# First loads, weight splits and memsets of each stage issued in the stage before it, and eight direct sums in the last attention step

### Which function is being tuned?

```python
# layer 0
q = ln(x, g_sa, b_sa)
q = q + mha(q, q, q, sa_wq, sa_wk, sa_wv, sa_wo)        # self-attention over 2048 keys
q = ln(q, g_qca, b_qca)
q = q + mha(q, ln(ctx, g_kca, b_kca), ln(ctx, g_vca, b_vca), ca_wq, ca_wk, ca_wv, ca_wo)
h = ln(q, g_out, b_out)
x = q + relu(h @ w1.T + b1) @ w2.T + b2                 # 2048 hidden units
# layer 1
o = attention(x @ Wq.T + bq, ctx @ Wk.T + bk, ctx @ Wv.T + bv) @ W_o.T + b_o
out = ln(o + x, ln_gamma, ln_beta)
```

### Which lines change?

Buffers that two neighbouring stages both need are placed so that the earlier stage can fill them: an arena at the top of SBUF lies under the end of `a`, under `b` and under `c`, and other buffers are kept open from `c` to `g`. The first loads of a stage move into the last part of the stage before, behind waits that the place is free. The queries, keys and values of `b`'s first steps are loaded in `a` after the stores of its last even chunk have landed; the weights and rows of `c` in `b`'s steps 28 and 30; the first oT and x of `d` at the start of `c`; the first rows and two quarters of weights of `m` in `d`; the rows and weights of `f` in the last round of `m`; the first two x of `g` at the start of `f`. `b`'s TensorE waits for the memsets of ones only before the first score. `c` and `f` make the low parts of all weights before the keys are copied out. In the MLP's first norm the bias is added to x after the norm's output is made. In the last step of `b`, eight of the 16 key tiles are summed directly on TensorE and the other eight by GpSimd (7 adds).

The diff, cut:

```diff
+class Handed:
...
+    def __init__(self, nc, ctx):
+        PLACES, WORDS = 7, GROUP * CHUNK
+        pad = nc.sbuf_top % 512 // 4
+        ctx.enter_context(nc.sbuf_tensor("handed", [P, PLACES * WORDS + pad], F32, side="right"))
+        start = nc.sbuf_top
+        assert start % 512 == 0
+
+        def at(place, name, shape, dt):
+            return nc.alloc_sbuf_tensor_at(name, shape, dt, offset=start + place * WORDS * 4)
+
+        self.k = at(0, "b_k_stack0", [P, GROUP, SEQ], F32R)
+        self.v = at(4, "b_v0", [P, KT, P], F32)
+        self.q = [at(5 + i, f"b_q_stack{i}", [P, GROUP, CHUNK], F32R) for i in range(2)]
+
+        self.stage = {n: [at(2 * i + j, f"a_{n}T{p}0", [P, KC, CHUNK], F32R) for j, p in enumerate(("hi", "lo"))]
+                      for i, n in enumerate("qk")}
+        self.vst = at(4, "a_v0", [P, TILES, D], F32)
+        self.xin, self.xn = at(5, "a_xin0", [P, TILES, D], F32), at(6, "a_xn0", [P, TILES, D], F32)
+
+        self.w = [at(i, f"c_{n}", [P, KC, D], F32) for i, n in enumerate(("wk", "wv"))]
+        self.raws = [at(2 + i, f"c_raw{i}", [P, KC, D], F32) for i in range(3)]
+        self.rows = at(5, "c_ctx", [CTX, BATCH, D], F32)
+        self.gb = at(6, "c_gb", [CTX, 4, D], F32)
+        self.k_loaded, self.v_loaded = (ctx.enter_context(nc.semaphore(f"{n}_loaded0")) for n in ("k", "v"))
+        self.q_loaded = [ctx.enter_context(nc.semaphore(f"q_loaded{i}")) for i in range(2)]
+
+
...
+                        hand_over()
+
+            def hand_over():
+
+                for n in ("xn", "q", "k", "v"):
+                    sp_alone.wait(sp, stored[0][n].sem, stored[0][n].at(CHUNKS, 0))
+                load_stack(sp, handed.q[0], [d[0:P, 0:CHUNK] for d in (q_hi_d, q_hi_d, q_lo_d)], handed.q_loaded[0])
+                load_stack(sp, handed.k, [d[0:P, 0:SEQ] for d in (k_hi_d, k_lo_d, k_hi_d)], handed.k_loaded)
+                sp.dma_start(handed.v[:], v_d[0:SEQ, 0:P].rearrange("(t p) n -> p t n", p=P)).then_inc(handed.v_loaded, 16)
+                load_stack(sp, handed.q[1], [d[0:P, CHUNK:2 * CHUNK] for d in (q_hi_d, q_hi_d, q_lo_d)],
+                           handed.q_loaded[1])
...
-    DIRECT = (6, 10, 13, 15)
-    ADDED = [kt for kt in range(KT) if kt not in DIRECT]
-    ADDS = len(ADDED) - 1
+    ADDS = KT - 4 - 1
+
+    def direct(s):
+
+        return (6, 10, 13, 15) if s + 1 < ALL_STEPS else (2, 4, 6, 8, 10, 12, 14, 15)
+
...
@@ -574,9 +623,6 @@
                 sp.dma_start(oT_d[(s // STEPS) * P:(s // STEPS + 1) * P, tokens(s)], o_sb[s % 2][:]).then_inc(
                     o_stored[s % 2], 16)
-            load_q(0)
-            load_k(0, 0)
-            load_q(1)
...
                 if s + 1 < ALL_STEPS:
                     send_rows(s + 1)
+                if s == ALL_STEPS - CHUNKS:
+
+                    sp.wait_ge(pv_done, s * KT)
+                    for i in range(2):
+                        context.load_weight(sp, i)
+                    context.weights.load(sp)
+                elif s == ALL_STEPS - 2:
+
+                    sp.wait_ge(pv_done, s * KT)
+                    context.load_rows(sp)
+                    context.load_vectors(sp)
             store_o(ALL_STEPS - 1)
             for i in range(2):
...
         def _(pe):
-            pe.wait_ge(ones_made, len(STREAMS))
...
                     last = pe.matmul(psum[h * DH:(h + 1) * DH, O_BANK, :], vt[b][:, kt, h * DH:(h + 1) * DH],
                                      probs[g % PBUF][:, h, :], start=(kt == 0), stop=(kt == KT - 1))
-                if kt in DIRECT:
-                    if kt == DIRECT[0]:
+                if kt in direct(s):
+                    if kt == direct(s)[0]:
                         past(pe, inv_steps, 3 * s - 2)
                     for h in range(GROUP):
                         last = pe.matmul(psum[h * DH:(h + 1) * DH, L_BANK, :], ones[:],
-                                         probs[g % PBUF][:, h, :], start=(kt == DIRECT[0]), stop=False)
+                                         probs[g % PBUF][:, h, :], start=(kt == direct(s)[0]), stop=False)
                 last.then_inc(pv_done, 1)
             def sum_added(s):
-                pe.wait_ge(adds, (s + 1) * ADDS)
+                pe.wait_ge(adds, s * ADDS + len(added_in(s)) - 1)
...
                 unit(1, u)
+            pe.wait_ge(ones_made, len(STREAMS))
...
-                        act.wait_ge(adds, step * ADDS + max(which, 1))
+                    step, used = divmod(g - PBUF, KT)
+                    if g >= PBUF and used in added_in(step):
+                        act.wait_ge(adds, step * ADDS + max(added_in(step).index(used), 1))
                     for h in range(GROUP):
...
+class ContextInputs:
+
...
+
+    def load_rows(self, sp):
+        sp.dma_start(self.rows, self.sources[0].rearrange("(b n) d -> n b d", b=BATCH)).then_inc(self.loaded, 16)
+
+    def load_vectors(self, sp):
+        if self.norms:
+            for i in range(2):
+                for j in range(2):
+                    load_broadcast(sp, self.gb[i][j], self.norms[i][j], self.vectors_loaded)
+        if self.biases:
+            sp.dma_start(self.vectors[0], self.biases[0]).then_inc(self.vectors_loaded, 16)
+            load_broadcast(sp, self.vectors[1], self.biases[1], self.vectors_loaded)
+
+    def load_weight(self, sp, i):
+        sp.dma_start(self.w[i], self.sources[1 + i].rearrange("(c p) n -> p c n", p=P)).then_inc(self.w_loaded[i], 16)
+
+
+def context_keys(nc, const, name, inputs, keys, values, load_ahead):
...
-        loaded, veps_made, rstd_made = sem("loaded"), sem("veps_made"), sem("rstd_made")
+        veps_made, rstd_made = sem("veps_made"), sem("rstd_made")
         steps, normed, filled, emptied = sem("vector_steps"), sem("normed"), sem("filled"), sem("emptied")
-        LOADS = 1 + (4 if norms else 0) + (2 if biases else 0)
-        w_loaded = [sem(f"{n}_loaded") for n in ("wk", "wv")]
-        raws = [sb(f"raw{i}", [P, KC, D]) for i in range(len(jobs))]
-        weights = Weights(nc, ctx, name, jobs, [a[:] for a in raws])
+        JOBS = len(weights.jobs)
         block = ctx.enter_context(nc.Block())
         @block.sync
         def _(sp):
-            sp.dma_start(rows[:], ctx_d.rearrange("(b n) d -> n b d", b=BATCH)).then_inc(loaded, 16)
...
                     dve.tensor_copy(values[:, b, :], src).then_inc(emptied, 1)
-            for n in range(1, len(jobs)):
-                weights.make_lo(dve, n)
...
+class CrossRooms:
+
+
...
+    def load_first(self, sp):
+        if self.first:
+            self.load_oT(sp, 0)
+            self.load_xin(sp, 0)
+        else:
+            self.load_x(sp, 0)
+        for v, d in zip(self.vec, self.vectors):
+            load_broadcast(sp, v[:], d, self.params)
+        if not self.first:
+            sp.dma_start(self.q_bias[:], self.q_bias_d).then_inc(self.params, 16)
+            self.load_x(sp, 1)
+
...
+                    sp_alone.wait(sp, *read[("turn", h - 2, KC - 1)])
+                    if h == HALVES - 1:
+                        sp.wait_ge(*after)
+                    rooms.load_x(sp, h)
                 elif kind == "load_y":
                     if h > 1:
...
+                    if first and h == 1:
+
+                        sp.wait_ge(stored[0], 16)
+                        after.load_rows(sp)
+                    if first and h == HALVES - 3:
+
+                        sp.wait_ge(oT_lo, HALVES)
+                        sp.wait_ge(*read[("out0", HALVES - 1, TILES - 1)])
+                        after.weights.load(sp, range(2))
...
+
+
+    QUARTERS = [(1, 0), (1, 1), (2, 0), (1, 2), (2, 1), (1, 3), (2, 2), (2, 3)]
+
+    def __init__(self, nc, ctx, x_d, w1_d, w2_d, gain_d, bias_d, raws):
+        def sb(n, shape):
+            return ctx.enter_context(nc.sbuf_tensor(f"m_{n}", shape, F32))
...
+    def load_rows(self, sp):
+        sp.dma_start(self.x0[:], rows_of(self.x_d[0:CHUNK, :])).then_inc(self.loaded0, 16)
+        for v, d in zip((self.gain, self.bias), self.sources):
+            load_broadcast(sp, v[:], d, self.norm_loaded)
+
...
+        gain, bias, b2, x_d = rooms.gain, rooms.bias, sb("b2", [P, D]), rooms.x_d
+        x = [rooms.x0, rooms.raws[1]]
...
-            for v, d in ((gain, gain_d), (bias, bias_d), (b2, b2_d)):
-                load_broadcast(sp, v[:], d, params)
+                    if last and s == 0:
+
+                        context.load_rows(sp)
+                        weights.ready(sp)
+                        context.load_weight(sp, 0)
+                        sp_alone.wait(sp, stored[0].sem, stored[0].at(N, 0))
+                        context.load_weight(sp, 1)
+
+            load_broadcast(sp, b2[:], b2_d, params)
             sp.dma_start(b1[:], b1_d).then_inc(params, 16)
-            weights.load(sp, range(BEFORE_X))
+            weights.load(sp, range(2, BEFORE_X))
             weights.ready(sp, BEFORE_X - 1)
             body(0, False)
             for it in range(1, N - 1):
                 body(it, False)
```

(111 more changed lines are left out.)

176 lines of the change are left out of this document (92 added, 84 removed).

### Where does the old version spend its time?

How to read it: one execution, slowest core, us unless ns; L and a number is a source line. 1 busy time by engine, 2 the same in 40 slices (tenths; PEclk the granted TensorE clock), 3 DMA queues, 4 the chain that set the end, 5 groups by cost and what they waited for, 6 DMA issues and landing times. The chain is left out here.

```text
span 3767.7 us, 53766 instructions
## 1 busy us (share of the span) xinstructions
PE 3536.7 (94%) x21504; PEld 2329.0 (62%) x21504; DVE 2358.2 (63%) x3793; ACT 1733.0 (46%) x3865; POOL 1977.0 (52%) x555
## 2 busy tenths in 40 slices
PE   7997999999999999999999679997999999988997
PEld 6884544444444444444444268885788888866776
DVE  5555877777777777777775257774544333324777
ACT  2110666666666566666666336555211111115665
POOL 0001899999999999999999512222000000002444
PEclk9996999999999999999999789998999999999999
DMA  5654202020020202012000221102200000012211
GB/s 198 220 190 117 62 23 68 21 59 23 15 68 21 68 24 59 21 26 66 12 24 7 73 83 57 68 35 76 79 23 27 35 29 23 12 61 88 68 60 66
DMA packets 115725, 221.96 MB, mean 59 GB/s; under 512 B 5725, under 2 KB 22109, under 8 KB 112402
## 3 DMA queue, kind: packets, MB, share of 16 engines
q1 hardware_dynamic: 110962, 209.59, 18.0%
q10 hardware_dynamic: 4512, 8.91, 0.7%
HBM read 134.08 MB, written 83.89 MB: 58 GB/s over the span
## 5 line engine op out<-in xcount | busy, mean ns | idle before, releaser
L546 POOL TENSOR_TENSOR b_added<-b_added,b_probs 128x2048 f32<-128x2048 f32 x320 | 1466.5, 4583 | 60.9 <-ACT b_probs L712 23.8
L725 DVE TENSOR_REDUCE b_part_max<-b_psum 128x1 f32<-128x512 f32 x2048 | 1253.5, 682 | 388.4 <-PE b_psum L613 383.4
L712 ACT ACTIVATE b_probs<-b_psum 128x512 f32<-128x512 f32 x2048 | 1043.2, 619 | 674.8 <-PE b_psum L628 663.4
L613 PE MATMUL b_psum<-b_k_stack,b_q_stack 96*128 96x512 f32 x2048 | 886.7, 440 | 46.4 <-DMA b_k_stack<-k_hi_scratch 26.9
L628 PE MATMUL b_psum<-b_q_stack,b_k_stack 98*128 98x512 f32 x2048 | 797.2, 408 | 7.0 <-ACT b_probs L712 4.1
L613 PEld LDWEIGHTS b_psum<-b_k_stack,b_q_stack 96*128 96x128 f32 x2048 | 393.9, 192 | 447.9 <-DVE b_part_max L725 192.9
L638 PE MATMUL b_psum<-b_probs,b_v 128*32 128x512 f32 x4096 | 509.2, 604 | 0.0
L628 PEld LDWEIGHTS b_psum<-b_q_stack,b_k_stack 98*128 98x128 f32 x2048 | 387.4, 190 | 166.3 <-ACT b_probs L712 124.3
L1480 ACT ACTIVATE m_relu<-m_psum,m_b 128x512 f32<-128x512 f32 x128 | 88.3, 690 | 543.3 <-PE m_psum L115 537.2
L1393 POOL TENSOR_TENSOR m_rstd<-m_veps,minus_half 128x4 f32<-128x4 f32 x8 | 11.5, 1440 | 565.1 <-DVE m_veps L1508 565.1
L1539 DVE CAST m_hidden_hi<-m_relu 128x512 fp32r<-128x512 f32 x128 | 54.4, 425 | 346.6 <-ACT m_relu L1480 346.6
(11 more groups left out here) (208 smaller groups left out, 5235.6 us busy)
## 6 DMA issues: line engine op xcount, KB each, us to landing
b_q_stack<-q_hi_scratch SPq DMA_DIRECT2D x64, 256.0 KB, 4.4
b_k_stack<-k_hi_scratch SPq DMA_DIRECT2D x16, 1024.0 KB, 13.3
a_xin<-x ACTq DMA_DIRECT2D x8, 1024.0 KB, 9.8
xn_scratch<-a_xn SPq DMA_DIRECT2D x8, 1024.0 KB, 6.3
q_hi_scratch<-a_qThi SPq DMA_DIRECT2D x8, 1024.0 KB, 4.0
q_lo_scratch<-a_qTlo SPq DMA_DIRECT2D x8, 1024.0 KB, 6.2
k_hi_scratch<-a_kThi SPq DMA_DIRECT2D x8, 1024.0 KB, 5.1
k_lo_scratch<-a_kTlo SPq DMA_DIRECT2D x8, 1024.0 KB, 10.8
```

The lines of the kernel that those rows point to most:

```text
L546: pool.tensor_tensor(total, first_term, probs[g % PBUF][:], ALU.add).then_inc(adds, 1)
L613: pe.matmul(psum[:, UNIT_BANKS + n % UB, :], qst[s % QBUF][0:STACK, h, t * P:(t + 1) * P], kst[b][0:STACK, h, c * 512:(c + 1) * 512], star ...
L712: act.activation(probs[g % PBUF][:, h, :], psum[:, SCORE_BANKS + n % SB, :], ACT.Exp, scale=SCALE).then_inc(exped, 1)
L725: dve.tensor_reduce(part_max[s % 2][:, u // CHUNKS, u % CHUNKS:u % CHUNKS + 1], psum[:, UNIT_BANKS + n % UB, :], AX.X, ALU.max).then_inc(u ...
```

### How fast was the old version?

| what | number |
| --- | --- |
| median of 3 runs | 3772.98 us (3770.44 to 3776.72) |
| profiled execution: its time, its span | 3769.47 us, 3767.7 us |
| PE busy / DVE / ACT / POOL | 3536.7 (94%) / 2358.2 (63%) / 1733.0 (46%) / 1977.0 (52%) us |
| mean granted TensorE clock | 0.97 of full |
| last step of `b`, 2050 to 2120 us: POOL busy in each 10 us | 9.71, 9.86, 9.44, 9.71, 9.71, 9.86, 9.71 us |
| the same stretch, ACT busy in each 10 us | 7.09, 4.17, 7.68, 5.40, 5.74, 5.69, 4.41 us |
| exponential, ACT b_probs (64 in a step) | mean 619 ns |
| score product, PE L628 (64 in a step); weighting product, PE L638 (128 in a step) | 797.2 us for 2048; 509.2 us for 4096 |
| POOL memsets of `b`'s stacks | 9.89 us within 310 to 320, 3.88 us within 320 to 330 |
| granted clock, 310 to 380 us; 380 to 390; after 390 us | 0.50; 0.72; 1.00 |
| VectorE in 340 to 370 us | 10.00 us busy of each 10 |

### Did it help?

Faster: a run takes 1.8% less time than it did.

The changed kernel takes 3705.59 us in the median of four runs (3703.32 to 3707.41), the kernel before 3772.6 us in the median of four (3770.44 to 3776.72): a ratio of 0.9818 (95% interval 0.9806 to 0.983), 67.0 us less. The forecast was 96 us less and a range of 3655 to 3702 us. The profiled execution after has a span of 3701.5 us (3767.7 before); TensorE's busy time is 3535.1 us against 3536.7, so nearly all that went is idle time.

What follows compares the result with a forecast made beforehand. With TensorE busy 94% of the span, only edge idle time and stretches paced by another engine could be won: 81 us at six edges, 12 in `b`'s last step, 3 from the clock, together 96; predicted 3678 us, range 3655 to 3702.

Steps and rivals of the forecast that it cites:

- the edge into self-attention: Start of `b`: of TensorE's 26.9 us wait, about 24 us go, with the memsets under units that VectorE paces.
- the last attention step: Last step of `b`, paced by GpSimd: with seven adds for 11 it takes 43 us against some 55; about 12 go.
- into the projection behind the context: Start of `d`, a 19.2 us wait: loads and ScalarE's work order fall away, one high and one low split stay; about 14 go.
- into the MLP: Start of `m`, a 27.6 us wait: the norm of four tiles, about 13 us, stays, so 14 go.
- into the two stages of layer 1: Starts of `f` and `g`: loads go, but low parts of both weights now stand ahead of the keys; 17 of 20.4 go.
- The rival: Moved loads collide with stores and delay keys: all 96 us return, some 10 are added, 3783 us; given little, slower 0.02.
- the load alone: Start of `b`: claimed that TensorE's first wait of 26.9 us there is only the load.
- the DMA queues are mostly idle in it: Tails of stages, here `a`'s: claimed mostly idle DMA queues there, the reason the rival of 3783 us got little chance.
- GpSimd's adds (50.4 us): Last step of `b`: 11 adds of 4.583 us pace it; seven would be 32.1 us.
- the next limit at 43 us: Last step of `b` after the change: estimate from ScalarE's 39.6 us of exponentials and four more direct tiles on TensorE.
- the edge into the context's keys: Start of `c`, a 21.5 us wait: the DMA part of 12.2 us goes, the context's norm of 9.3 stays; 12 go.
- The 3 us for the clock: Behind each idle stretch the clock stands at half; shorter idle stretches give back perhaps 3 us.

### Why was the prediction right in direction and too large in size?

**The main cause.** The kernel became 67.0 us faster (3772.6 to 3705.59 us) because TensorE no longer idles so long at the six edges between stages: by the starts of its products in the two traces, 63.9 of the 66.2 us by which the span fell lie there. Its six first waits fell from 115.6 to 54.0 us while its busy time stayed (3536.7 and 3535.1 us). With the MLP's first loads alone put back where they were, its edge grew by 6.4 us and the kernel took 3713.32 us, 7.7 us more. What holds the gain under the 96 us forecast is in the main two places: the edge into self-attention (11.2 of 24 us) and the last attention step (1 of 12).

**Right: edges give time, and little is taken back.** The edges into the projection behind the context (14 forecast, 14.1 measured), into the MLP (14 and 13.0) and into the two stages of layer 1 (17 together, 8.1 + 9.2 = 17.3) came out as summed. Only the MLP's was tried alone; for the others the sums agree, but their terms were not tested. The rival, loads that collide with stores so that tails grow as much as heads shrink, did not occur as a whole, but it did occur at one edge, the next one.

**Wrong: the edge into self-attention, 24 forecast, 11.2 measured.** Two steps failed. The first, and the smaller, was that the wait of 26.9 us there was "the load alone". Before the change the last product of the projection began at 304.4 us, and the next stage opened only at 310.10 us, after the last store, issued at 305.64 us, had landed. Those 5.7 us don't go with the load, so of the gap of 27.3 us some 21.5 could be won at most, not 24.

The second was that the load fits under the tail of the projection because the DMA queues are mostly idle in it. They were about half used (DMA share 0.43 to 0.48 between 280 and 310 us), and the moved loads filled the rest and more: share 1.02 to 1.05 over the same 30 us. The loads of keys and queries run at about 200 GB/s, while the stores run at about 400. The last chunk's stores came behind them: the last one took 13.3 us from issue to landing in place of 4.1, and landed near 318 us instead of near 310, and the stage can't close before that. With 1.75 MB of those loads taken back to the start of self-attention (first values and second queries, neither of which its first products need) the last store took 8.3 us, the gap fell from 16.1 to 10.1 us and the kernel took 3699.06 us, 72.6 less than before. So the moved loads themselves held the edge open, and 6 us of it are to be had by moving less. Some 4 us more than the 5.7 us of before remain, with the first queries and keys still moved; whether those hold it was not tested.

SyncE's queue was held for 18.6 us in one issue in that tail. Whether issuing from another engine would help was not tried. The Trainium skill ("DMA: Bandwidth & Descriptors", section "Issuing engines are not separate DMA queues") says that transfers from all issuing engines end up on the same 16 DMA engines; no run here shows it. By that rule another issuer would not have moved more bytes in the tail, since the engines were full; it could still have let the stores go earlier among them.

**Wrong: the last attention step, 12 forecast, about 1 measured.** The forecast took GpSimd's adds (50.4 us) for what paces the step and put the next limit at 43 us, from ScalarE's 64 exponentials of 619 ns (39.6 us) and four more direct tiles on TensorE. GpSimd did pace it: with four direct tiles in the old order TensorE waited 4.2 us for it at the end. What failed is the next limit. With GpSimd relieved the step still took 52.4 us against 53.4. The 39.6 us is not what ScalarE needs, as its instructions overlap: eight in a row take 4.03 us, so 64 take about 32 us.

The next limit was the order of TensorE's program: eight scores and then all weighting products, with three score buffers. ScalarE runs dry during the weighting (2.62 us idle in the trace of the step) and TensorE waits for ScalarE in the scores. With the same products interleaved, the stretch from the last score made for a maximum to the last product of self-attention took 67.5 us instead of 74.0. My estimate is that 3.4 of these 6.5 us are the turns themselves (eight rounds of eight exponentials, each 5.93 us instead of 6.36 at a granted clock of 1.00) and the rest is the clock: in the old order it fell to 0.50 twice in the stretch, and one round took 8.00 us; interleaved it stayed at 1.00.

With the sums as before (four tiles) in the old order the stretch took 75.5 us; with eight direct tiles 74.0; with four in the interleaved order 75.2, TensorE waiting 10.0 us for GpSimd; with both 67.5. Either cure alone gives 0.3 to 1.5 us, both together 8.0. Against the kernel before (75.0 us) both together are 7.5 us, so the 12 us were too much even without the turns; TensorE is then shown busy for 9.55 us of each 10, and what limits it there was not tested.

**Wrong in size: the edge into the context's keys, 12 forecast, 8.3 measured.** The step that failed was that the whole 12.2 us that VectorE was shown waiting for the norm's vectors would go. After the change it still waits 3.97 us there, now for the stage to close: the last scaling and the end of self-attention ran inside that wait. A wait is put down to what ended it, and what else had to happen during it is seen only once the named cause is gone.

**Right number, partly by luck: the MLP's edge, 14 forecast, 13.0 measured.** 14 us were forecast for loads alone. The loads are 6.4 us (with them put back VectorE's idle time ahead of the norm's statistics rose from 5.05 to 11.46 us); 2.3 us came otherwise, about 1.5 of them because VectorE no longer waits for the MLP's two biases ahead of the norm (worked out from the times of landing, not tried alone); and 4.3 us came from a wait that the forecast passed over. It keeps GpSimd's addition of the bias off the norm's last pass. With only this wait undone that pass took 7.02 us instead of 2.74 and the gap grew from 15.4 to 19.7 us. The Trainium skill ("SBUF — State Buffer", section "Who interferes with whom") says that a VectorE instruction with two inputs in SBUF contends with a GpSimd instruction that reads SBUF, and calls the port pair that the two share an exclusive lock. The trace agrees: 7.02 us is close to 2.74 for the pass alone plus 4.49 for the addition.

**The 3 us for the clock.** They can't be told apart. The longest stretch at the lower clock, at the start of self-attention, gave nothing: from its first product to its last unit, a score made for a maximum, it took 1714.2 us before and 1714.0 after. All stretches outside the edges and the last attention step gave about 1 us together, among them 2.1 us lost in the MLP's body; but that body took 715.3 us before, 715.4 us in one of the changed kernels of this study, with the same code, and 717.0 to 717.7 in the others, so a difference of 2 us in it has no cause that was found here.

### What carries over to other kernels?

A load that is moved under a busy stretch must be summed with what the DMA engines already carry there, at its own rate, and against what closes the stretch: move only what the next stage's first products need, and leave the rest where nothing waits on it. When a pacing engine gets less work, look for the next limit in the program order of the others (who runs dry while who works) and at the granted clock, not only in their sums of busy time, and take those sums from the busy time of a run of instructions, not from the mean of one; two near-equal limits each make a cure of the other look worthless. Of a wait for a load only the part is won in which nothing else was still finishing, and an addition on GpSimd beside VectorE can cost VectorE its whole length.

### What did the runs show that was not expected?

The moved loads of keys ran at about 200 GB/s with all DMA engines busy (218 GB/s at a share of 1.02 from 280 to 290 us), while stretches of the stores ran at 374 to 408 GB/s at a share of 1.04 and 1.05 (300 to 310 us, in the changed kernel and in the one with fewer loads moved). So a megabyte of such a load takes about twice the DMA time of a megabyte of stores. It is not so for every load: the values, which are written to 128 partitions, ran at 336 to 354 GB/s where they were loaded alone, the keys and queries in pieces of 32 partitions at about 200.

A VectorE pass of 2.74 us took 7.02 us when GpSimd's addition started at the same time, and 2.74 again when GpSimd waited. GpSimd's addition, 4.49 us beside that pass, took 6.44 us when it started just after VectorE had begun other work with two inputs in SBUF (2.29 us, of which 2.06 were left; 4.49 + 2.06 = 6.55).

The clock fell in the middle of busy work: in the old order of the last attention step, TensorE waited some 0.3 us a round and was shown busy for over 9 us of each 10, and still its clock fell to 0.50 for some microseconds, at least twice in every profile with that order. Interleaved, with about the same busy time (9.55 us of each 10), it stayed at 1.00. Why it falls in one and not in the other is open.
